# Perceiver layer on one core: retention as a pipeline of tiles, last 65 keys dealt over column tiles, score quads issued ahead of tokens

## The chip, the cores and the metric

One NeuronCore of a Trainium2 chip runs the whole program in one launch. The metric is the device time of one execution in microseconds, the median over runs. PE is the matrix engine (TensorE), PEld its weight loads, DVE VectorE, ACT ScalarE, POOL GpSimd, SP the queue that issues the transfers.

## What is computed

The reference adds three residual layers to x of 16 items x 64 tokens x 256 channels:

```python
x = x + xattn(layernorm(x), ctx)      # 16 heads of 16, 1601 keys an item, int8-like Q and O projections
x = x + retention(layernorm(x))       # below
x = x + moe_ffn(layernorm(x))         # 16 experts, 4 of them a token, and a shared one

# retention, per head n: Q, K turned by position, decay matrix D
Q = apply_xpos(X @ W_Q, sin, cos, scale); K = apply_xpos(X @ W_K, sin, cos, 1 / scale); V = X @ W_V
Y = ((Q @ K.T) * D) @ V
Yn = (Y - mean(Y)) / sqrt(var(Y) + eps) * gn_weight + gn_bias      # over the 16 channels of a head
out = (silu(X @ W_G) * Yn) @ W_O
```

All of it is float32. In this program a plain float32 matmul is issued as two MATMUL instructions with a weight load each; one on operands typed fp32r as one.

## The kernel before

The 1024 tokens are 8 tiles of 128 (two items of 64). The program has four stages, each a block of five instruction streams (one per engine), written out by hand; inside a stage the streams meet at semaphores (`need(engine, name, t)` waits until tile t's signal is there), and every stage ends at a point that all engines reach before any goes on.

**First stage** (up to 56 us): weights are quantized, the queries of all tiles projected (`queries`), the first item's keys and values made.

**Cross-attention** (the block that ends with L947): a tile is 16 slots `u`, a slot is four heads' pair `j` of one half item: 128 rows (2 heads x 64 tokens) by 1601 keys. `tile` of the tensor stream (L751) issues in a slot: the turns (transposes) of the probabilities, groups 0 and 1 (`turn`, L692, 4 key tiles each); the next item's keys (`keys`, L178) and values (`values`, L188); turns of groups 2 and 3 (4 key tiles and the last 65 keys); in slots 4 and 12 `tokens` (L739), which sums the partial products of the item before over the column tiles (`fold`) and turns them to token rows; in slots 8, 10 and 14 `front_pe` (L519), a step of the tile before's output projection or norm; a quad of score products for the next quarter (`scores`, L674); and the value product of the slot before (`pv`, L711). `pv` multiplies 13 key tiles; key tile lt goes to the column tile z = lt % 4, partitions 32z to 32z+31 of a bank, so that four run side by side; the 13th, 65 keys, is alone:

```python
for lt in range(LT):
    rows = LAST if lt == LT - 1 else P
    z = lt % 4
    mm = pe.matmul(bank[32 * z:32 * z + 32, 0:P], vt[s][0:rows, lt, ...], pt[u % 2][0:rows, lt, :], ...)
```

`tokens` and `front_pe` write the bank that `values` of the same slot wrote and wait until ACT has copied those values out (`s_vo`). ACT's slot: `out_copied`, `exp` of the next slot (early, or after `keys_high` where j is 3), three of the four turned groups, `keys_high`, `values_out`, a `front_act` step. DVE's slot: one turned group (L907), `keys_low`, `tokens_out` in slots 4 and 12, the four `masked` operations on the quad's scores (L893), a `front_dve` part. POOL sums heads (`heads_out`) and splits the context.

**Retention** (from L1010): by phases over all eight tiles, each tile with one PSUM bank of its own (`bank_a`). Projection of Q and K for all tiles (L1235); rotation on DVE in pairs of tiles (L1133 to L1143); per tile the turn of Q and K (L1246) and the projection of V and gate; per tile a block-diagonal spread of Q by a 0/1 table `half` (three products on DVE, one on POOL, L1063), scores in two halves of eight heads, one after the other in the same bank (`ret_scores`, L1259), each multiplied with the decay on DVE (L1147), 32 value products (`ret_values`, L1268), and head statistics of six DVE operations (L1153 to L1160) with a root on POOL (L1074). Then, each for all tiles: three DVE products (root, gate times weight, gate times bias, the latter two prepared by POOL in L1079, L1080), turn (L1227), output projection, residual, row norm with POOL's root, turn, router logits, and the high and low parts of the normed tokens for the experts (L1217, L1196). POOL then splits the weights of expert blocks 0 and 1 (L994 to L1002, four operations each); the stage ends when all streams are through.

**Experts** (the last block, `chain_and_experts`): routing on DVE and ACT beside 25 blocks of gate, up and down products.

Of the kernel before, what the change touches and what calls it, by code (L numbers as in the profile page):

```python
# [12 lines left out]
P = 128  # L13
# [26 lines left out]
def perceiver_program(nc, x, ctx_t, mask, wq, wk_t, wv_t, wo, bq, bo_b, bv_b, w_qkvg, w_o, gnw_b, gnb_b,  # L40
                      gate_t, w_gu, w_dn, ident, half_sel, group_sel, fold_sel, cos_t, sin_t, decay, bk, out):
    with ExitStack() as ctx:
# [35 lines left out]
        half = sb(ctx, "half", [P, HH])  # L78
# [9 lines left out]
        gnw, gnb = mask0[:, 2 * C:3 * C], mask0[:, 3 * C:4 * C]  # L88
# [10 lines left out]
        with ExitStack() as ph:  # L99
# [125 lines left out]
            with ExitStack() as first:  # L225
# [37 lines left out]
                def _(sp):  # L263
# [8 lines left out]
                    sp.dma_start(half[:, :], half_sel).then_inc(s_in, 16)  # L272
# [34 lines left out]
                def _(dve):  # L307
# [33 lines left out]
                    dve.wait_ge(s_in, 64)  # L341
# [264 lines left out]
            def _(sp):  # L606
# [21 lines left out]
                for dst, src in ((gnw, gnw_b), (gnb, gnb_b), (cost, cos_t), (sint, sin_t), (dec, decay)):  # L628
                    sp.dma_start(dst, src).then_inc(s_ld, 16)
# [45 lines left out]
            def _(pe):  # L675
# [34 lines left out]
                def pv(n, u, b, project):  # L710
# [40 lines left out]
                def tile(i, first, last):  # L751
                    for u in range(SLOTS):
# [27 lines left out]
                        turn(i, u, 3)  # L780
                        if u % PAIRS == 4 and not (first and u == 4):
# [99 lines left out]
            def _(dve):  # L881
# [40 lines left out]
                def tile(i, first, last):  # L922
                    for u in range(SLOTS):
# [3 lines left out]
                        if not (last and h >= 2):  # L927
                            keys_low(dve, 4 * (h % 2) + j, 9 + n, bank_v[u % 2])
                        if u % PAIRS == 4 and not (first and u == 4):
                            b = 2 * i + u // PAIRS - 1  # L930
                            tokens_out(b, i if u > PAIRS else i - 1, 1 - u // PAIRS, bank_v[(u + 1) % 2])
                        hh, c = (h + 2, 0) if j == 3 else (h + 1, j + 1)
                        if not (last and hh > 3):
                            masked(i, hh, c)
# [11 lines left out]
                for part in range(4):  # L946
# [3 lines left out]
                          o_all, half, half_exp, qt_all, wr, wor, gw, gnw, gnb, cost, sint, dec, s_ld,  # L950
# [3 lines left out]
def chain_and_experts(nc, ctx, sb, sem, ev, need, hold, bank_s, bank_t, bank_x, bank_c, bank_o, ident_f, ident_b,  # L954
                      o_all, half, half_exp, qt_all, wr, wor, gw, gnw, gnb, cost, sint, dec, s_ld,
                      w_gu, w_dn, out):
    with ExitStack() as keep:
# [52 lines left out]
        with ExitStack() as ph:  # L1010
            lanes = range(TILES)

            def lane_sb(name, shape, dt=F32, n=TILES):
                return [sb(ph, f"{name}{a}", shape, dt) for a in range(n)]
# [4 lines left out]
            def halves(ap):  # L1019
                return ap.rearrange("p (k n) -> p k n", k=KC)  # L1020

            def heads(ap):
                return ap.rearrange("p (h d) -> p h d", d=D)


            oc = lane_sb("work", [P, C])
            xn = oc
            yc = [heads(b[:, :]) for b in oc]

            xnt = [qt_all[:, :, a * P:(a + 1) * P] for a in lanes]  # L1030
# [5 lines left out]
            ysq = [b[:, 0:H, :] for b in ra]  # L1036
            gb = [flat(b[:, H:2 * H, :]) for b in rb]

            rqt = lane_sb("ret_q_t", [P, KC, P])
            rkt = lane_sb("ret_k_t", [P, KC, P])  # L1040
            ht, x3s = rqt, rkt
            rqb = lane_sb("ret_q_blocks", [P, KC, 2, HH, N], n=2)
            ret = lane_sb("ret_scores", [P, KC, HH * N], n=2)
            gs = lane_sb("gate", [P, C])
            sc = lane_sb("o_scales", [P, 4])
# [4 lines left out]
            LANE_C = 3  # L1050
# [514 lines left out]
```

## Time and profile before

| | us |
|---|---|
| median of 3 runs | 1185.66 |
| the runs | 1185.0, 1187.59, 1185.66 |
| the profiled execution, its own time | 1187.49 |
| its span, first to last instruction | 1185.7 |

| engine | busy us | share of the span | instructions |
|---|---|---|---|
| PE | 1093.8 | 92% | 10946 |
| PEld | 917.6 | 77% | 10946 |
| DVE | 713.8 | 60% | 1905 |
| ACT | 618.4 | 52% | 1217 |
| POOL | 411.1 | 35% | 432 |

The span holds the instructions; the execution's own time adds 1.8 us around it. The granted clock of PE has two levels, 1.2 and 2.4 GHz; 0.950 is its mean over the span. A busy share is an average over the four stages, whose limits differ, so each stage is read by its own window.

### The profile page before, as it was taken

The page shows a single profiled execution, that of the slowest core. Times are in us where ns is not written, and L with a number is a line of the kernel's source. Part 1 is how long each engine was busy: PE and PEld are TensorE (multiplying, and loading weights), DVE is VectorE, ACT ScalarE, POOL GpSimd, SP SyncE. Part 2 cuts the span into 40 slices and gives each one's busy share as a digit, 9 for nine tenths or more (in the row PEclk, how much of TensorE's full clock was granted, in tenths as well). Part 3 has the DMA queues.
Part 4 walks back from the last instruction along what each step waited for, and adds up shares of the span by engine and source line. Part 5 has one row for each costly group of instructions (what it writes and reads, how often), then busy time and mean ns, then how long its engine had stood idle before and what let it go on. Part 6 is the DMA issues. An engine that isn't in the chain of part 4 may idle for free. (4 is left out here: it accounts for less than half of the span.)

```text
span 1185.7 us, 28616 instructions
## 1 busy us (share of the span) xinstructions
PE 1093.8 (92%) x10946; PEld 917.6 (77%) x10946; DVE 713.8 (60%) x1905; ACT 618.4 (52%) x1217; POOL 411.1 (35%) x432
## 2 busy tenths in 40 slices
PE   3899999999999999999999999975988589999997
PEld 2778888888888888888888888864445378888886
DVE  7665556666666665756656666652558654555554
ACT  1447676766666667766666667663200132222222
POOL 5224143252251332532424315001247324444441
PEclk9879999999999999999999999997976669999999
DMA  6123032031230330312303202020000004434341
GB/s 176 49 57 85 2 85 71 15 89 35 52 89 2 85 77 15 85 40 51 85 2 89 72 15 63 2 74 6 27 1 1 1 14 109 124 93 124 93 124 53
DMA packets 37866, 69.15 MB, mean 58 GB/s; under 512 B 4704, under 2 KB 29280, under 8 KB 37744
## 3 DMA queue, kind: packets, MB, share of 16 engines
q1 hardware_dynamic: 37744, 67.50, 21.0%
q8 instruction: 80, 1.31, 0.5%
q14 instruction: 42, 0.34, 0.1%
HBM read 66.37 MB, written 1.11 MB: 57 GB/s over the span
## 5 line engine op out<-in xcount | busy, mean ns | idle before, releaser
L893 DVE CUSTOM_DVE_ANT_0 probs<-scores,mask 128x384 f32<-128x384 f32 (+1 forms) x384 | 200.5, 572 | 137.7 <-PE attn_out L688 83.2
L706 PE MATMUL turned<-ident_f,probs 128*128 128x128 f32 (+1 forms) x1664 | 234.0, 279 | 15.5 <-ACT probs_t L831 14.3
L706 PEld LDWEIGHTS turned<-ident_f,probs 128*128 128x128 f32 (+1 forms) x1664 | 183.8, 141 | 49.7 <-issue 28.7
L822 ACT ACTIVATE probs<-probs,neg_max 128x1601 f32<-128x1601 f32 x128 | 208.3, 1627 | 14.4 <-DVE neg_max L901 14.4
L831 ACT ACTIVATE probs_t<-turned 128x512 f32<-128x512 f32 (+1 forms) x384 | 171.3, 484 | 19.0 <-PE turned L706 19.0
L639 POOL TENSOR_TENSOR out_masked<-out_copied,group 128x512 f32<-128x512 f32 x32 | 33.3, 1040 | 301.4 <-ACT out_copied L838 301.4
L1386 PE MATMUL turned<-x_high,wgu_parts 128*128 128x512 f32 x400 | 128.7, 403 | 0.8 <-PEq L1010 0.5
L159 POOL TENSOR_TENSOR ctx_parts<-ctx_raw,ctx_parts 128x768 fp32r<-128x768 f32 x64 | 114.8, 1794 | 5.1
L907 DVE COPY probs_t<-turned 128x512 f32<-128x512 f32 x128 | 88.3, 690 | 15.0 <-PE turned L706 13.5
L688 PE MATMUL scores<-keys_hi,queries 32*128 32x384 f32 (+1 forms) x768 | 87.1, 401 | 4.8 <-DVE neg_max_chunks L893 2.5
L185 PE MATMUL kv_proj<-ctx_parts,w_kv 128*128 128x384 f32 x384 | 85.6, 359 | 1.3 <-POOL ctx_parts L159 1.3
L157 POOL CAST ctx_parts<-ctx_raw 128x768 fp32r<-128x768 f32 x64 | 54.6, 853 | 92.8 <-PE kv_proj L196 52.6
L1386 PEld LDWEIGHTS turned<-x_high,wgu_parts 128*128 128x128 f32 x400 | 73.8, 194 | 15.0 <-issue 1.1
L196 PE MATMUL kv_proj<-w_kv,ctx_parts 128*128 128x256 f32 (+1 forms) x630 | 84.6, 282 | 0.0
L196 PE MATMUL chain<-w_kv,ctx_parts 128*128 128x256 f32 x618 | 83.1, 284 | 0.0
L185 PE MATMUL chain<-ctx_parts,w_kv 128*128 128x384 f32 (+1 forms) x360 | 83.0, 365 | 0.0
L196 PEld LDWEIGHTS kv_proj<-w_kv,ctx_parts 128*128 128x128 f32 (+1 forms) x630 | 81.2, 181 | 1.6
L688 PE MATMUL attn_out<-keys_hi,queries 32*128 32x384 f32 (+1 forms) x256 | 82.1, 400 | 0.0
L196 PEld LDWEIGHTS chain<-w_kv,ctx_parts 128*128 128x128 f32 x618 | 81.0, 190 | 0.1
L1415 ACT ACTIVATE acts_high<-acts 128x512 fp32r<-128x512 f32 x44 | 27.8, 632 | 101.8 <-DVE acts L1434 101.8
L1386 PE MATMUL turned<-x_low,wgu_parts 128*128 128x512 f32 x200 | 80.0, 400 | 0.0
L893 DVE CUSTOM_DVE_ANT_0 probs<-attn_out,mask 128x384 f32<-128x384 f32 (+1 forms) x128 | 73.0, 570 | 0.0
(304 smaller groups left out, 2032.5 us busy)
## 6 DMA issues: line engine op xcount, KB each, us to landing
ctx_raw<-in_ctx_t SPq DMA_DIRECT2D x48, 384.0 KB, 3.4
mask<-in_mask SPq DMA_DIRECT2D x32, 400.2 KB, 6.4
ctx_raw<-in_ctx_t SPq DMA_DIRECT2D x16, 450.0 KB, 4.0
wgu<-in_w_gu SPq DMA_DIRECT2D x25, 256.0 KB, 3.9
combine_rows<-combine_rows SPq DMA_DIRECT2D x20, 256.0 KB, 4.0
wdn<-in_w_dn SPq DMA_DIRECT2D x25, 128.0 KB, 3.9
combine_rows<-combine_rows SPq DMA_DIRECT2D x4, 448.0 KB, 3.9
combine_rows<-combine_rows SPq DMA_DIRECT2D x4, 384.0 KB, 3.9
```

The lines of the kernel that those rows point to most:

```text
L157: pool.tensor_copy(cx[c][:, 0], raw[c % 2][:, :, 0:CM[c]]).then_inc(s_hi, 1)
L159: pool.tensor_tensor(cx[c][:, 1], raw[c % 2][:, :, 0:CM[c]], cx[c][:, 0].bitcast(F32), ALU.subtract).then_inc(s_split, 1)
L185: mm = pe.matmul(bank[:, 0:CM[c]], w_kv[:, 0, h, a, m * P:(m + 1) * P], cx[c][:, z, a, :], start=(k == 0), stop=(k == 3 * KC - 1))
L196: mm = pe.matmul(bank[0:rows, C * h:C * (h + 1)], cx[c][:, z, a, at:at + rows], w_kv[:, 1, w, a, :], start=(k == 0), stop=(k == 3 * KC - 1))
L639: pool.tensor_tensor(om[:, :, :, :], oc[m][:, :, :, :], group[:, :].unsqueeze(1).unsqueeze(3).to_broadcast([P, 4, 2, N]), ALU.mult).then_i ...
L688: mm = pe.matmul(bank_4[j][:, 0:CM[c]], qb[s][r, m, z].rearrange("p h n -> p (h n)"), keys_part[r, m, cols], start=(k == 0), stop=(k == 2))
L706: mm = pe.transpose(bank_t[g % 2][0:rows, q * P:(q + 1) * P], sm[(u // 4) % 2][u % 4][:, lt * P:lt * P + rows], ident_f[:, :])
L822: act.activation(sm[m][j][:, :], sm[m][j][:, :], ACT.Exp, bias=nmin[:, m, j:j + 1], scale=-1.0, accum_out=sums[s][:, 4 * m + j:4 * m + j + ...
L831: act.activation(pt[u % 2][0:rows, 4 * g:4 * g + k, :], bank_t[g % 2][0:rows, 0:k * P].rearrange("p (t n) -> p t n", t=k), ACT.Copy).then_ ...
L893: dve.tensor_tensor_reduce(out=sm[m][j][:, CO[c]:CO[c] + CH[c]], in0=bank_4[j][:, 0:CH[c]], in1=mk[s][:, CO[c]:CO[c] + CH[c]], scale=-1.0, ...
L907: dve.tensor_copy(pt[u % 2][:, 4:8, :], bank_t[1][:, :].rearrange("p (t n) -> p t n", t=4)).then_inc(s_td, 1)
L1386: mm = pe.matmul(bank[:, :], wgu_p[b][:, w, g, a, :], x3[:, a, cols], start=(k == 0), stop=(k == 3 * KC - 1))
```

## The change

Three parts. **(1)** `pv` deals the 65 last keys: not one product of 128 query columns in column tile 0, but four of 32 query columns each, product z in column tile z (`tokens` sums the column tiles anyhow). **(2)** In PE's and DVE's slot the score quad and its four `masked` operations stand ahead of `tokens`/`tokens_out`, on PE also ahead of `front_pe`. **(3)** Retention is rewritten as one pipeline over steps: in step k each stream runs its parts in a fixed order, a part that is "b behind" on tile k - b; 15 steps for 8 tiles. Q is spread on ACT while it is copied out, by a two-column table `group` (two copies with a scale per partition) into blocks of two heads; scores are made for a pair of tiles in 32 products of 32 rows over four banks (`bank_j`); the gate is projected turned, for a pair of tiles; head norm is applied ahead of the turn and weight and bias during the copy out of the turn (ACT, a scale and a bias per partition); one DVE product applies the gate; squares are taken on ACT (`Square`); the low parts are made on POOL instead of DVE. The table `half` and its load go; `gnw` and `gnb` shrink to two columns.

```diff
                     bank = bank_v[(u + 1) % 2]
-                    for lt in range(LT):
-                        rows = LAST if lt == LT - 1 else P
+                    for lt in range(LT - 1):
                         z = lt % 4
-                        mm = pe.matmul(bank[32 * z:32 * z + 32, 0:P], vt[s][0:rows, lt, m * P + 32 * j:m * P + 32 * j + 32],
-                                       pt[u % 2][0:rows, lt, :], start=(lt < 4), stop=(lt >= LT - 4), skip_group_check=True)
+                        mm = pe.matmul(bank[32 * z:32 * z + 32, 0:P], vt[s][:, lt, m * P + 32 * j:m * P + 32 * j + 32],
+                                       pt[u % 2][:, lt, :], start=(lt < 4), stop=False, skip_group_check=True)
+
+                    for z in range(4):
+                        mm = pe.matmul(bank[32 * z:32 * z + 32, 32 * z:32 * z + 32],
+                                       vt[s][0:LAST, LT - 1, m * P + 32 * j:m * P + 32 * j + 32],
+                                       pt[u % 2][0:LAST, LT - 1, 32 * z:32 * z + 32], start=False, stop=True, skip_group_check=True)
                     mm.then_inc(s_pv, 1)
...
                         turn(i, u, 2)
                         turn(i, u, 3)
+                        hh, c = (h + 2, 0) if j == 3 else (h + 1, j + 1)
+                        if not (last and hh > 3):
+                            scores(i, hh, c)
                         if u % PAIRS == 4 and not (first and u == 4):
...
                             front_pe(pe, i - 1, {8: 0, 10: 1, 14: 2}[u], bank_v[(u + 1) % 2])
-                        hh, c = (h + 2, 0) if j == 3 else (h + 1, j + 1)
-                        if not (last and hh > 3):
-                            scores(i, hh, c)
```

(`masked` moves ahead of `tokens_out` in the DVE stream in the same way.) The parts of the new retention, as each stream orders them; the number is how many tiles behind:

```python
+ PE   steps((5, head_turned), (1, pair_scores), (0, queries_keys), (3, ret_values), (0, ret_v_proj), (1, pair_gate),
+            (0, rotated_turned), (5, out_proj), (7, logits), (6, normed_turned))
+ DVE  steps((2, decay_rest), (4, square_sums), (5, gated), (1, decay_first), (6, normed), (0, rotate), (3, head_sums),
+            (3, centred), (4, head_normed), (5, residual), (5, moments))
+ ACT  steps((5, head_out), (0, ret_v_out), (1, gate_out), (3, squared), (0, rotated_out), (6, normed_out))
+ POOL for j in range(2): split_weights(pool, j, j, 0)
+      steps((4, head_roots), (7, low_part), (5, row_root))
```


## Rows read from the trace of the kernel before

**Rows 1.** The page: PE's granted clock in 40 slices of 29.6 us; the costliest group.

```profile
PEclk9879999999999999999999999997976669999999
...
L893 DVE CUSTOM_DVE_ANT_0 probs<-scores,mask 128x384 f32<-128x384 f32 (+1 forms) x384 | 200.5, 572 | 137.7 <-PE attn_out L688 83.2
```

**Rows 2.** Windows: us, then PE, PEld, DVE, ACT, POOL busy, PEclk, DMA share, GB/s.

```profile
161.50:256.15 94.65, 93.30 (x1114) 81.24 (x1114) 59.87 (x183) 65.33 (x131) 32.95 (x34) 1.00 0.21 55
...
829.40:956.00 126.60, 102.99 (x768) 61.39 (x768) 82.33 (x185) 19.71 (x58) 59.06 (x64) 0.74 0.02 7
```

**Rows 3.** Timeline of PE, a slot with tokens (start us, us, what, count, idle before).

```profile
376.60 0.71 PE L706 MATMUL turned<-ident_f,probs 128*128 128x128 f32 x5
377.45 1.12 PE L745 MATMUL chain<-fold,out_heads 128*64 128x32 f32 x16
...
378.71 0.45 PE L688 MATMUL scores<-keys_hi,queries 32*128 32x384 f32 x3
...
379.44 1.06 PE L735 MATMUL kv_proj<-probs_t,values 128*32 128x128 f32 x26
```

**Rows 4.** Timeline of ACT in the same slot.

```profile
376.80 0.60 ACT L212 ACTIVATE values<-chain 128x512 f32<-128x512 f32 x1 [0.66 <-PE chain L196]
```

**Rows 5.** Timeline of PE, a value product and the next turn.

```profile
401.46 1.06 PE L735 MATMUL kv_proj<-probs_t,values 128*32 128x128 f32 x26
...
402.25 0.27 PE L735 MATMUL kv_proj<-probs_t,values 65*32 65x128 f32 x1
402.45 1.09 PE L706 MATMUL turned<-ident_f,probs 128*128 128x128 f32 x8
```

**Rows 6.** Timeline of PE, the last slot of an item.

```profile
394.98 0.71 PE L706 MATMUL turned<-ident_f,probs 128*128 128x128 f32 x5
395.62 0.44 PE L688 MATMUL scores<-keys_hi,queries 32*128 32x384 f32 x3
...
396.35 1.06 PE L735 MATMUL chain<-probs_t,values 128*32 128x128 f32 x26
397.60 0.52 PE L706 MATMUL turned<-ident_f,probs 128*128 128x128 f32 x3 [0.18 <-ACT probs_t L831]
```

**Rows 7.** Timeline of PE, a slot with a front product.

```profile
411.63 0.71 PE L706 MATMUL turned<-ident_f,probs 128*128 128x128 f32 x5
412.49 0.39 PE L530 MATMUL chain<-wo_qt,o_int_t 128*128 128x256 bf16 x2
```

**Rows 8.** Timeline of PE in the retention stage.

```profile
838.84 5.31 PE L1235 MATMUL scores<-values,qt_all 128*128 128x512 f32 x12
...
865.95 1.08 PE L1259 MATMUL turned<-ret_q_blocks,ret_k_t 128*64 128x512 f32 x4 [0.86 <-DVE ret_scores L1147]
...
870.86 3.60 PE L1268 MATMUL turned<-ret_v,ret_scores 64*64 64x16 f32 x64
...
889.14 2.04 PE L1268 MATMUL chain<-ret_v,ret_scores 64*64 64x16 f32 x64
```

**Rows 9.** Groups by form, 829.4 to 956 us (busy us, mean ns, idle before).

```profile
L1074 POOL TENSOR_TENSOR gn_stats<-gn_stats,power 128x16 f32<-128x16 f32 x8 | 23.4, 2927 | 0.7
...
L1147 DVE TENSOR_TENSOR ret_scores<-scores,values 128x512 f32<-128x512 f32 x6 | 4.0, 689 | 1.8 <-PE scores L1259 1.8
...
L1159 DVE TENSOR_REDUCE gn_stats<-rotated 128x16 f32<-128x256 f32 x8 | 3.4, 420 | 0.3
...
L1204 ACT ACTIVATE ret_k_t<-scores 128x256 f32<-128x256 f32 x6 | 2.4, 394 | 1.7 <-PE scores L1227 1.7
```

**Rows 10.** Timeline of ACT: table loads.

```profile
849.47 1.28 ACT L1204 ACT_TABLE_LOAD   x1
...
955.96 1.28 ACT L1418 ACT_TABLE_LOAD   x1 [4.06 <-PEq L1010]
```

**Rows 11.** Timeline of POOL: first and last of the eight weight splits' instructions.

```profile
947.54 0.60 POOL L994 CAST wgu_parts<-wgu 128x512 fp32r<-128x512 f32 x1
...
953.58 0.79 POOL L1002 TENSOR_TENSOR wdn_parts<-wdn,wdn_parts 128x256 fp32r<-128x256 f32 x1
```

More of the change, by code:

```diff
@@ L627, in _ @@
                     sp.dma_start(dst, src.rearrange("(k p) n -> p k n", p=P)).then_inc(s_ld, 16)
[L628 removed]
+                for dst, src in ((gnw, gnw_t), (gnb, gnb_t), (cost, cos_t), (sint, sin_t), (dec, decay)):
                     sp.dma_start(dst, src).then_inc(s_ld, 16)
@@ L928, in tile @@
                             keys_low(dve, 4 * (h % 2) + j, 9 + n, bank_v[u % 2])
+                        hh, c = (h + 2, 0) if j == 3 else (h + 1, j + 1)
+                        if not (last and hh > 3):
+                            masked(i, hh, c)
                         if u % PAIRS == 4 and not (first and u == 4):
@@ L1049, in chain_and_experts, with steps @@
             gst = lane_sb("gn_stats", [P, 4, H])
-            LANE_C = 3
-            bank_a = [bank_t[0], bank_t[1], bank_x, bank_c, bank_s[0], bank_s[1], bank_s[2], bank_o]
-            s_step = [sem(f"chain_dve{a}") for a in lanes]
+            bank_a, bank_z, bank_v = bank_t, bank_x, bank_c
+            bank_j = [bank_s[0], bank_s[1], bank_s[2], bank_o]
             blk = ph.enter_context(nc.Block())
+            def steps(*parts):
+                for step in range(STEPS):
+                    for behind, part in parts:
+                        if 0 <= step - behind < TILES:
+                            part(step - behind)
             @blk.sync
@@ new lines, in _, with rotated_out, ret_v_out, gate_out @@
+            @blk.scalar
+            def _(act):
+                def rotated_out(t):
+                    need(act, "qk_turned", t)
+                    for b in range(2):
+                        act.activation(rqb[t][:, :, :, b, :], bank_a[t % 2][:, 0:C].rearrange("p (k s n) -> p k s n", k=KC, s=2),
+                                       ACT.Identity, scale=group[:, b:b + 1])
+                    act.activation(flat(rkt[t][:, :, :]), bank_a[t % 2][:, C:2 * C], ACT.Copy).then_inc(ev("rk_ready"), 1)
+                def ret_v_out(t):
+                    need(act, "v_done", t)
+                    act.activation(rv[t][:, :], bank_v[:, 0:C], ACT.Copy).then_inc(ev("rv_ready"), 1)
+                def gate_out(t):
+                    if t % 2:
+                        return
+                    need(act, "gate_done", t // 2)
+                    act.activation(flat(gt[t // 2][:, :, :]), bank_j[0][:, :], ACT.Silu).then_inc(ev("gate_ready"), 1)
+                def squared(t):
+                    need(act, "yc_done", t)
+                    act.activation(ysq[t][:, :, :], yc[t][:, :, :], ACT.Square).then_inc(ev("ysq_ready"), 1)
+                def head_out(t):
+                    need(act, "h_turned", t)
+                    for k in range(KC):
+                        ins = act.activation(ht[t][:, k, :], bank_z[:, k * P:(k + 1) * P], ACT.Identity, bias=gnb[:, k:k + 1],
+                                             scale=gnw[:, k:k + 1])
+                    ins.then_inc(ev("ht_affine"), 1)
+                def normed_out(t):
+                    need(act, "xn3_turned", t)
+                    act.activation(flat(x3s[t][:, :, :]), bank_v[:, 0:C], ACT.Copy).then_inc(ev("x3s_ready"), 1)
+                    need(act, "x3s_ready", t)
+                    act.activation(x3h[:, :, t * P:(t + 1) * P], x3s[t][:, :, :], ACT.Copy).then_inc(ev("x3h_ready"), 1)
+                steps((5, head_out), (0, ret_v_out), (1, gate_out), (3, squared), (0, rotated_out), (6, normed_out))
@@ L1518, in shape_tables @@
     decay = np.where(n >= m, gammas[None, :, None] ** np.maximum(n - m, 0).astype(f), 0.0).astype(f)
-    return dict(ident=ident, half_sel=half, group_sel=group, fold_sel=fold, cos_t=cos_t, sin_t=sin_t, decay=decay)
+    return dict(ident=ident, group_sel=group, fold_sel=fold, cos_t=cos_t, sin_t=sin_t, decay=decay)
 def kernel(**inputs):
```

416 lines of the change are left out of this document (200 added, 216 removed).

## The prediction

> **What bounds it now.** I read the stages first, by windows. A tile of cross-attention takes 94.65 us and PE is busy for 93.30 of them at full clock [rows 2]: PE is the bound there, its clock shows 9 tenths or more, the 2.4 GHz level, from slice 4 to 27 [rows 1], and whatever leaves its queue shortens the stage unless a wait takes the place. The costliest group is DVE's masking, with 137.7 us idle before it [rows 1]: DVE waits for PE. Retention takes 126.6 us; PE is busy for 103.0, DVE for 82.3, POOL for 59.1, ACT for 19.7, and the clock is 0.74 [rows 2]. No engine fills it: phases alternate, and PE's 103 is stretched by the low clock (the 64 value products take 3.60 us at one level and 2.04 at the other [rows 8]). Then I read PE's timeline slot by slot for the gaps.
>
> **Part 1, the 65 keys.** The 26 instructions of a value product start at 401.46, the last at 402.25, the next turn at 402.45 [rows 5]. Six rounds of four side by side and one pass alone make 7 intervals in 0.79 us: 0.113 each, the same whether four run or one. So the two lone passes take 0.226. Dealt, they are two rounds of four passes over 32 columns. No row has that shape. Nearest from above: `fold`, 32 columns over 64 weight columns, 20 instructions between 377.45 and 378.71 [rows 3], 0.063 each, one after the other; the weight load sets that pace. Half the weight columns and half the streaming should take about half, 0.033, since here both sides shrink. Two rounds: 0.066 (bounds 0.054, the 128-column pass scaled to 32 columns, and 0.126). Saved: 0.16 a slot (0.10 to 0.17). Six more instructions and weight loads are issued; PE's stream runs ahead of the array there, I take them as hidden, and the upper bound of 0.126 stands for them if not.
> The Trainium skill, "TensorEngine Tiling (Array Packing)", section Instruction Overhead, speaks against it: each matmul has about 60 cycles of overhead, one over a single column is as long as one over 60, and tiling should not take from a dimension that is already small. Scaled from 0.113 for 128 columns that would make a round 0.053 and the saving 0.12; `fold` at 0.063 can't tell this from its weight load.
> In which slots does it count? At 397.60 the turn waited for ACT: the value product's last pass starts about 0.79 after 396.35, the turn follows 0.46 later instead of 0.20 [rows 6]. That is the late exponential (ACT: keys, exponential, values, turned group, in a row from the end of the keys product); the chain starts ahead of the change, so slots 7 and 15 keep their length and only wait longer. 14 of 16 slots gain. Seven full tiles give 98 slots; in the last tile, whose second half has no keys and values to make and leans on ACT, I count 8 plus some 2 of the rest. 108 x 0.16 = 17.3 us.
>
> **Part 2, quads first.** Turns end their issue at 377.04 (376.60 + 0.71 less one turn's 0.27 [rows 3, 5]); `tokens` starts at 377.45, 0.41 later, because ACT's values end at 377.40 [rows 4]. Without that wait turn to score takes 0.20 (395.42 to 395.62 [rows 6]). With the quad between, the 0.7 us of scores cover the copy: 0.21 a time, 14 times, 2.9 us. The front product has the same gap (412.07 to 412.49 [rows 7]); but it runs in the same array form as the turns, and between quad and value product it needs one more change of form, 0.09 (0.20 against 0.11 between turns). Slot 8 has no such wait: +0.09; slots 10 and 14: -0.12 each. 0.15 a tile, seven times, 1.0 us. New behind it: `tokens_out` now stands after four masks of 0.57 with some 0.48 pace [rows 1], about 2.1 us later than before, and PE's keys of the next slot wait for it. Mask start 1.1 us after the turns, plus 2.0, plus 0.8 for its two operations: 3.9; PE reaches those keys at 4.0. No stall by 0.1, up to 0.5 if the masks start late (15 times, 7 us, in the range). The DVE operations queued behind it (front part 0, the turned group) are needed 0.5 us later still.
> Cross-attention: 17.3 + 2.9 + 1.0 = 21.2 us less.
>
> **Part 3, retention.** Removed: on DVE three spreads and three of six statistics operations a tile, the gate products and low parts; on POOL a spread and two gate products. Added: on ACT one copy, a square, one bias-and-scale; on POOL the low part. Prices at full clock: a pass of 512 columns 0.44 (5.31 / 12 [rows 8]), so 0.22 for 256 and 0.11 for 128; DVE 0.69 for 512 elements, 0.42 for 256; ACT 0.39; POOL's head root 2.93 [rows 9]; a hand-over 0.05 [rows 4] plus 0.16 by which a PE record outlasts its issue. Pair scores: 64 instructions over 128 columns, eight tiles (four row groups, two column halves) side by side if they overlap as the two column halves do in [rows 8] (4 passes of 512 in 1.08, not 1.77): 8 rounds of 0.11, 0.9 and 0.1 for the form; alternately 1.8.
> A full step then costs PE: 0.22 (head turn) + 1.77 (Q, K) + 2.04 (values) + 0.88 (V) + 0.44 (turn) + 0.88 (output) + 0.44 + 0.22 (logits, turn) = 6.9, plus 1.0 (scores, even steps) or 1.77 (gate, odd). DVE: decay 1.38, rotation 0.69 + 0.42 + 0.33 + 0.69, six of 0.42, statistics 0.6, small waits 0.6: about 7.4. ACT about 4.1, POOL about 4.9 (root, low part, row root). PE leads, but a step also has inner waits: the turn of Q and K waits for the rotation 2.2 us after its projection; pair scores wait for ACT's three copies (1.5 after the turn, covered only once output and head turns stand between); values wait for the last decays.
> Step by step in us, start to start on PE: 6.5 (the first projection partly at the low clock, since the single-file stretch before it has pulled slice 28 down to 7 tenths [rows 1]), 4.9, 7.3 (1.5 for the copies, 1.5 for the rotation), 7.1, 7.9, 8.3, 8.2, 8.9: 59.1 for steps 0 to 7. Then there are no projections, and DVE sets the pace: steps 8 and 9 6.6 and 6.0; 10 and 11 5.5 and 6.0, each with POOL's 2.93 root in the middle; the last tile's remaining chain (turn, gate, output, residual, moments; row root, turn; two copies, low part) 3.9 + 2.0 + 1.5 = 7.4: 31.5. I add 3 for PE's low clock in steps 8 to 10, where it is half idle (values 3.60 for 2.04), and 0.3 for the end. 94 us against 126.6: 32.6 less. The other side of the bounds: 80 if the waits overlap, 129 below.
> POOL's weight splits (from 947.54 to 954.37, 6.8 us [rows 11]) move to the head of the stage, where POOL is free until step 4, some 26 us in. No cost; behind the last low part they would have been naked, as the stage's end waits for all streams (ACT is free and starts its load only at 955.96 [rows 10]). The smaller tables and the missing `half` load save transfers that nobody waits for: 0. The router reads another bank: 0.
>
> **Sum.** -21.2 - 32.6 = -53.8. The profiled execution (1187.5 of its own, span 1185.7) lies 1.8 above the median; 1187.5 - 53.8 = 1133.7, and the median 1185.7 - 53.8 = 1131.9. I say 1133.
>
> **Rivals.** Differences under 0.2% (2.4 us) can't be told from none.
> (a) The forecast, 1120 to 1146: 0.52.
> (b) A short matmul's floor: round 0.053, gain 0.12 a slot. 108 x 0.04 = 4.3 back: 1137. 0.10. (The page named above says it.)
> (c) PE's gain in attention is eaten by ACT: its turned groups end 0.3 to 0.4 us ahead of need in late slots, so little more than 0.16 is to be had; if chains as in [rows 6] rule everywhere, 17 come back: 1150. For it: that gap. Against: most slots show none. 0.10.
> (d) The clock stays at 1.2 GHz in the pipeline. Steps 0 to 7 go to some 94, the end to 35: 129, and the total to 1169. For it: 0.74 now [rows 2], and the value products sit in the low stretches. Against: in steps 1 to 7 PE has work nearly always, half of it dense projections. 0.10.
> (e) `Square` is not in the table set of the gate's function: two loads of 1.28 [rows 10] per pair of tiles, ACT's, 10 us, all of it on the copies' path at worst: 1143. In the trace Copy runs in either set; Square is not shown. The Trainium skill, "ScalarE: Activation LUTs", section on table sets, names relu, copy, identity and abs as filler of every set and leaves Square open; no row decides. 0.05.
> (f) Retention shorter, 80 us: 1119. 0.05.
> (g) The deal doesn't do what it says: four products of one slot run one after another, 8 x 0.063 = 0.50 for 0.226, +35 instead of -17: 1185. Against: four do run side by side in [rows 5]. 0.03.
> (h) Slower: the step's in-order queues lock, PE waiting for DVE's whole step and the reverse: 8.2 + 7.4 = 15.6 a step for steps 0 to 7, 125 + 31.5 = 156, total about 1194. It turns slower than before from 14.8 a step. For it: every tile now needs each engine twice or more in each step, and two banks serve Q and K. Against: each wait's source is issued a step or several products earlier. 0.05.
> Faster 0.92, same 0.03, slower 0.05. The range 1116 to 1157 leaves out (d), (g), (h): 0.18.
>
> **What would show it.** Right: `pv` with 32 instructions, its last two rounds under 0.04 apart; a tile of attention at about 91.8 us; `tokens` 0.9 us after the turns with no 0.41 gap; retention 94 us, steps of 8 to 9 us with PE above 85% busy at full clock; no third table load before the end of retention. Wrong: a tile above 94 (c or g), `tokens_out` delaying the next keys, retention's clock at half level over steps 2 to 7 (d), steps above 10 us with PE and DVE busy in turn (h).

## The result, and the profile after

The changed kernel takes 1142.53 us (median of 4 runs, 1139.1 to 1143.83) against 1186.4 for the kernel before (4 runs): ratio 0.9615, interval 0.9591 to 0.9639. That is 43.9 us less, where the prediction's sum said 53.8. Its range, 1116 to 1157, holds the time; the point, 1133, lies 9.5 us below it. Each stage below is read from one profiled execution: attention differs by up to 1 us, retention and the experts' stage by up to 2.8, between executions of the same code. The profiled execution took 1143.5 us, its span is 1141.7.

The page of the changed kernel, the same rows as [rows 1] (a slice is 28.5 us here):

```profile
PEclk9879999999999999999999999999799599999999
...
L895 DVE CUSTOM_DVE_ANT_0 probs<-scores,mask 128x384 f32<-128x384 f32 (+1 forms) x384 | 200.4, 572 | 142.9 <-PE scores L686 74.8
```

PE is still the bound of attention (DVE's masking idles more, 142.9 for 137.7 us). There are fewer slices below 9 in retention (7 and 5 tenths, where there were 7, 7, 6, 6 and 6). The windows of the same two stretches as [rows 2], a tile of attention and retention, in the same columns:

```profile
163.00:255.20 92.20, 91.12 (x1211) 81.55 (x1211) 59.99 (x180) 65.62 (x130) 32.96 (x34) 1.00 0.21 57
811.00:910.30 99.30, 82.70 (x992) 63.09 (x993) 54.38 (x121) 29.72 (x78) 43.49 (x48) 0.83 0.03 9
```

A tile is 2.45 us shorter (94.65 to 92.20), retention 27.3 (126.6 to 99.3); DVE has 28 us less work there, POOL 15.6. The span divides like this (us; from PE's first turn to the last value product, to the first retention product, to the first expert product, to the end):

| | before | after | difference | forecast |
|---|---|---|---|---|
| up to the first turn | 69.2 | 70.2 | +1.0 | 0 |
| attention | 744.8 | 725.9 | -18.9 | -21.2 |
| between | 15.5 | 14.9 | -0.6 | 0 |
| retention | 126.7 | 99.3 | -27.4 | -32.6 |
| experts | 229.5 | 231.4 | +1.9 | 0 |

The first line is scatter: that stage is the same in all kernels of this study, and takes 68.1 to 70.2. Three differences from the forecast are left to explain: 2.3 us in attention, 5.2 in retention, 1.9 in a stage that the change does not touch.

PE's timeline over a value product, the counterpart of [rows 5], shows the dealt passes:

```profile
302.46 0.86 PE L732 MATMUL kv_proj<-probs_t,values 128*32 128x128 f32 x24
303.13 0.25 PE L736 MATMUL kv_proj<-probs_t,values 65*32 65x32 f32 x8
303.31 0.33 PE L704 MATMUL turned<-ident_f,probs 128*128 128x128 f32 x1
```

In the instruction records the last full round starts at 303.026, the first dealt round at 303.135, the second at 303.169 and the turn at 303.312. So the dealt rounds start 0.034 apart, which is what I estimated (0.033). The prediction made 0.053 of the Trainium skill, "TensorEngine Tiling (Array Packing)", Instruction Overhead, by taking its 60 cycles for 60 of this type's columns; this trace does not agree with that reading. Taken as cycles of 2.4 GHz the page's figure is 0.025 us, an estimate that 0.034 does not contradict.

A slot with tokens, PE's timeline (turns, quad, tokens, value product), then DVE's (the last mask and the token operations):

```profile
370.14 0.71 PE L704 MATMUL turned<-ident_f,probs 128*128 128x128 f32 x5
370.78 0.44 PE L686 MATMUL scores<-keys_hi,queries 32*128 32x384 f32 x3
...
371.50 1.12 PE L747 MATMUL chain<-fold,out_heads 128*64 128x32 f32 x16
372.45 0.38 PE L749 MATMUL chain<-sums,ident_f 128*64 128x8 f32 x4
372.76 0.86 PE L732 MATMUL kv_proj<-probs_t,values 128*32 128x128 f32 x24
```

```profile
373.15 0.55 DVE L895 CUSTOM_DVE_ANT_0 probs<-attn_out,mask 128x384 f32<-128x384 f32 x1
...
373.74 0.26 DVE L916 RECIPROCAL rtok<-chain 64x16 f32<-64x16 f32 x1
374.10 0.43 DVE L919 TENSOR_TENSOR o_all<-chain,rtok 64x256 f32<-64x256 f32 x1
```

The quad follows the last turn's issue (370.14 + 4 x 0.11) by 0.20, and the values' copy, for which tokens waited before, ends under its cover (at 370.94). The token operations end at 374.53, and the keys of the next slot start behind them, 1.06 us after its turns; in the slot after it there is no such wait, and it is 0.85:

```profile
373.62 1.09 PE L704 MATMUL turned<-ident_f,probs 128*128 128x128 f32 x8
374.68 1.30 PE L184 MATMUL chain<-ctx_parts,w_kv 128*128 128x384 f32 x6
...
379.45 1.09 PE L704 MATMUL turned<-ident_f,probs 128*128 128x128 f32 x8
380.30 0.95 PE L184 MATMUL kv_proj<-ctx_parts,w_kv 128*128 128x384 f32 x4
```

Retention, step 10 of the pipeline (counted from 0): PE's timeline, and DVE's behind it.

```profile
889.48 1.49 PE L1150 MATMUL scores<-mask,ret_q_blocks 128*128 128x256 f32 x3
890.76 3.43 PE L1170 MATMUL attn_out<-mask,ret_k_t 128*128 128x16 f32 x16
894.03 0.67 PE L1160 MATMUL chain<-ident_f,rotated 128*128 128x128 f32 x2
```

```profile
892.02 0.39 DVE L1221 TENSOR_REDUCE gn_stats<-rotated 128x16 f32<-128x256 f32 x1
896.36 0.42 DVE L1230 TENSOR_TENSOR ret_q_blocks<-ret_q_blocks,gate_t 128x256 f32<-128x256 f32 x1 [3.96 <-ACT ret_q_blocks L1277]
```

The router's logits of four tiles stand in one block, 3.43 us at the low clock, ahead of the turn that ACT, and then DVE, wait for. PE's granted clock is 1.0 from 814.5 to 879.4 and then 0.5, the 1.2 GHz level, for 34.1 us.

The experts' beginning: PE's two waits, and SP's and POOL's timeline around the second.

```profile
922.84 0.60 PE L1402 MATMUL kv_proj<-ident_f,combine 128*16 128x128 f32 x4 [3.81 <-DVE combine L1508]
```

```profile
944.51 0.79 PE L1413 MATMUL turned<-x_high,wgu_parts 128*128 128x512 f32 x1 [2.18 <-POOL wgu_parts L998]
```

```profile
935.31 0.34 SPq L1362 DMA_DIRECT2D combine_rows<-comb  x1
937.24 0.34 SPq L986 DMA_DIRECT2D wgu<-in_w_gu  x1
```

```profile
942.10 0.61 POOL L996 CAST wgu_parts<-wgu 128x512 fp32r<-128x512 f32 x1 [10.54 <-DMA wdn<-in_w_dn]
942.78 1.59 POOL L998 TENSOR_TENSOR wgu_parts<-wgu,wgu_parts 128x512 fp32r<-128x512 f32 x1
```

SP issues the load of the fourth expert's weights (937.24) only behind the store of the router's table, for which it waits (935.31); POOL's split of them into two parts starts at 942.10, 31.8 us into the stage, 19.3 behind PE's turn of the router's weights (922.84), and 4.9 behind the issue of the load. The same in the kernel before:

```profile
984.50 0.34 SPq L984 DMA_DIRECT2D wgu<-in_w_gu  x1
987.74 0.61 POOL L994 CAST wgu_parts<-wgu 128x512 fp32r<-128x512 f32 x1 [8.95 <-DMA wdn<-in_w_dn]
```

There it is 31.6 us into the stage, 18.5 behind the turn, but 3.2 behind the issue. PE waits 2.18 us where it waited 0.30. Of these 1.9 us, 0.8 are PE's coming sooner (19.5 us behind the turn for 20.3), and 1.1 the split's ending later (21.5 for 20.4): the second transfer of the load, for which POOL waits too, landed 4.3 us behind its issue and 2.6 in the kernel before.

### The profile page after: what moved, and what is told of

It reads as the page before. It is cut to its first block and busy times, and to the rows that moved or that the text cites. A ratio compares the mean times of both kernels' runs of the same rounds, so it can differ in the third digit from the quotient of the medians.

```text
span 1141.7 us, 30521 instructions
## 1 busy us (share of the span) xinstructions
PE 1055.8 (92%) x11938; PEld 921.1 (81%) x11938; DVE 687.8 (60%) x1841; ACT 630.0 (55%) x1237; POOL 395.4 (35%) x416
## 3 DMA queue, kind: packets, MB, share of 16 engines
q8 instruction: 88, 1.44, 0.5%
## 5 line engine op out<-in xcount | busy, mean ns | idle before, releaser
L895 DVE CUSTOM_DVE_ANT_0 probs<-scores,mask 128x384 f32<-128x384 f32 (+1 forms) x384 | 200.4, 572 | 142.9 <-PE scores L686 74.8
L704 PE MATMUL turned<-ident_f,probs 128*128 128x128 f32 (+1 forms) x1664 | 232.8, 278 | 18.7 <-ACT probs_t L833 17.5
```

Of the source, the lines that this page charges most:

```text
L704: mm = pe.transpose(bank_t[g % 2][0:rows, q * P:(q + 1) * P], sm[(u // 4) % 2][u % 4][:, lt * P:lt * P + rows], ident_f[:, :])
L895: dve.tensor_tensor_reduce(out=sm[m][j][:, CO[c]:CO[c] + CH[c]], in0=bank_4[j][:, 0:CH[c]], in1=mk[s][:, CO[c]:CO[c] + CH[c]], scale=-1.0, ...
```

## The experiments

**The parts one by one.** The first run is the kernel before with the deal alone, the diff of the value product (lines 730 to 738 of the changed kernel); the second with the quad's calls moved up on PE and its masks on DVE (lines 783 to 785, 931 to 933); the third the changed kernel with both undone.

> The kernel before with the deal of the last 65 keys alone (order of quads and tokens and the old retention kept). Theory: in the changed kernel the last full round of a value product is followed by the first dealt round after 0.109 us, by the second after 0.034 and by the next turn after 0.143: 0.286 in all, against 0.42 before, so 0.135 a slot where PE sets the pace. 14 slots of 16 in seven tiles and some 10 in the last, 108 x 0.135 = 14.6 us less, a tile of attention 1.8 to 1.9 us shorter; slots 7 and 15 unchanged. Rival, my forecast's size: 0.16 a slot, 17.3 us less. Rival, a reader that waits later takes it back: under 8 us. Retention and experts as before, within 1 us.

> The kernel before with the score quad ahead of tokens and front products (on PE, and its masks ahead of them on DVE), the value product and retention as before. Theory: slots 4 and 12 lose 0.22 each, slots 10 and 14 some 0.2 each (their extra gain over the ordinary slots in the changed kernel was 0.2), slot 8 gains 0.1 in length, slots 5 and 13 lengthen by 0.15 and 0.07 since the next keys wait for the token operations behind the masks: 0.44 + 0.4 - 0.1 - 0.22 = 0.5 a tile, 4 us less in all. Rival, my forecast's terms: 2.9 + 1.0 = 3.9 with slots 5 and 13 unchanged and slots 10 and 14 at -0.12. The two give the same total and differ in slots 5, 10, 13 and 14. Rival: the waits only move, under 1 us.

> The changed kernel with the old value product and the old order of quads and tokens: the new retention alone. Theory, parts are independent: attention as before (slot 0 to the last value product 744.8 us), retention 99 us against 126.6, the time 25 to 27 us under the kernel before. Rival: the part of the gain seen in the changed kernel hangs on how attention ends (the clock that PE enters with), then retention differs from 99.3 by over 2 us. The experts' stage, 1.8 longer in the changed kernel at dips of the clock that the kernel before has elsewhere: if the new retention causes it, it is 231 to 232 us here again and 229 to 230 in the two runs without it.

Slots of a full tile (median of six tiles, us) in the traces, ten of the sixteen:

| slot | 0 | 4 | 5 | 7 | 8 | 10 | 12 | 13 | 14 | 15 | tile |
|---|---|---|---|---|---|---|---|---|---|---|---|
| before | 4.74 | 7.24 | 5.82 | 5.47 | 4.86 | 6.39 | 7.25 | 5.76 | 6.44 | 5.52 | 94.67 |
| deal alone | 4.61 | 7.12 | 5.72 | 5.51 | 4.72 | 6.27 | 7.11 | 5.62 | 6.30 | 5.50 | 92.83 |
| quad alone | 4.74 | 7.02 | 5.82 | 5.47 | 4.96 | 6.20 | 7.02 | 5.77 | 6.23 | 5.50 | 93.93 |
| changed kernel | 4.61 | 6.89 | 5.84 | 5.51 | 4.83 | 6.04 | 6.88 | 5.69 | 6.11 | 5.47 | 92.22 |

Deal alone: 1173.44 us, ratio 0.9863 (0.9842 to 0.9884); attention 729.7, 15.1 less, a tile 1.84. The theory holds: 0.10 to 0.17 in each slot but 7 and 15, 0.135 on average. The retention stage did not stay within 1 us, though: 133.4 in this trace.

```profile
814.90:948.20 133.30, 110.78 (x768) 66.70 (x768) 83.21 (x185) 19.81 (x58) 59.87 (x64) 0.69 0.02 7
```

The same 768 products, DVE with the same work within a microsecond, and the clock at 0.69 instead of 0.74: the old retention's length hangs on when the clock is granted, and moves by 7 us with it (125.8 in the next run's trace).

Quad alone: 1184.21 us, ratio 0.9955 (0.9936 to 0.9974); attention 739.1, 5.7 less, a tile 0.74 where 0.5 was expected. Slot 8 is 0.10 longer and slots 10 and 14 some 0.20 shorter as the theory said; but slots 5 and 13 do not lengthen here. The stall of the keys is of neither part: it appears when the deal's shorter value product brings PE to the keys 0.13 earlier than the token operations allow. 15.1 + 5.7 = 20.8 apart, 18.9 together.

New retention alone: 1160.99 us, ratio 0.9754 (0.9731 to 0.9778). Attention 744.3, retention 98.8: the new retention takes the same time behind either attention. The experts' stage is 233.1 here (231 to 232 expected), and 228.1 and 228.6 in the two kernels with the old retention (229 to 230 expected), so its length follows the new retention. Which of the many changes inside the new retention brings how much of the 27 us was not run apart.

**The logits' block.** A tile's logits go into the second half of the bank that takes V, one tile a step:

```
-    if t == 3: pe.wait_ge(ev("ret_ready"), 2 * TILES)
-    for a in range(4) if t == 3 else range(t, t + (t > 3)):
-        need(pe, "x3s_ready", a)
+    need(pe, "x3s_ready", t)
+    if t == 0: need(pe, "rv_ready", TILES - 1)
...
-            mm = pe.matmul(bank_j[3][:, a * E:(a + 1) * E], ...
+            mm = pe.matmul(bank_v[:, C + t * E:C + (t + 1) * E], ...
```

> The changed kernel with the router's logits of a tile in the unused half of the V bank, one tile a step from step 7 on, in place of the first four tiles in one block of step 10 (the bank of the scores is free only then). Theory, the block of 3.4 us at the 1.2 GHz level in PE's queue ahead of the turns that POOL's and DVE's chain waits for is what made step 10 last 11.0 us instead of some 5.5 to 6: three of its four tiles leave (2.6 us), steps 7 to 9 take them for 0.4 to 0.9 us each in waits; step 10 comes to about 8.4 us, retention to 96.5 to 98, the time 1.3 to 3 us under the changed kernel's, ratio to before about 0.960. Rival: the length of step 10 is the clock's and POOL's root chain, step 10 stays above 10 us and the time is unchanged. Rival: the logits in steps 7 to 9 lengthen them by as much, the time is unchanged though step 10 is shorter.

1141.52 us, ratio 0.9603 (0.9581 to 0.9625), not to be told from 0.9615 by the whole time. In the trace the block is a quarter:

```profile
891.00 0.87 PE L1169 MATMUL chain<-mask,ret_k_t 128*128 128x16 f32 x4
```

From one head turn to the next, steps 8 to 10 took 6.6, 7.2 and 11.0 us in the changed kernel and 6.3, 8.3 and 8.5 here. With the block cut step 10 is shorter by the 2.6 us expected; but steps 7 to 9 together are 1.2 longer, as the second rival said. Retention is 97.9, 1.4 less. That gain is small against the clock's: the changed kernel's retention stands untouched in three later runs and takes 99.3, 98.1 and 97.0 us there, and with the block in place step 10 lasts 8.8 in the last of them, where the clock was up for 3.4 us of it. Only against the traces in which the clock stayed low for the same 34.1 us (99.3, 99.3, and 98.8 behind the old attention) is it 0.9 to 1.4.

**The clock in the late steps.** Idle products wherever PE waits:

```
+    def filler(place):
+        def part(step):
+            for _ in range(FILL.get((place, step), 0)):
+                pe.matmul(bank_a[1][:, :], wr[:, 0, 0:P], wr[:, 0, 0:2 * C], start=True, stop=True)
...
```

> The changed kernel with 27 idle products (512 columns, into the bank of the odd tile's projection, read by nobody) in PE's queue where PE waits in steps 8 to 13 of retention: 3 behind step 8's normed turn, 4 behind step 9's head turn, 17 in the steps 9 to 12, 3 to 4 in front of each long wait, and 4 in step 13. Theory, the clock falls to the 1.2 GHz level at 68 us of the stage because PE idles there, and what follows runs at half pace to 102 us: value products 3.1 for 2.04 (twice), the logits' block 3.4 for 1.7, turns and output products 2.0 for 1.1 a step (4 steps): some 7 to 8 us; with the fillers the granted clock stays at 1.0 to the experts, retention comes to 92 to 95 us, the time 4 to 7 us under the changed kernel's. Rival, the late steps are set by the chain over ACT, DVE and POOL (a root of 2.93 a tile, copies, residual, moments): the clock stays up but the stage loses under 2 us. Rival, fillers are themselves in the way, or the clock falls in spite of them: no change, or up to 3 us longer.

1141.79 us, ratio 0.9621 (0.9596 to 0.9646). The windows of the whole stage, and of it from 68 us on:

```profile
809.00:909.80 100.80, 94.32 (x1047) 64.19 (x1047) 54.06 (x121) 30.09 (x78) 43.55 (x48) 0.97 0.03 9
877.20:909.80 32.60, 32.13 (x238) 20.11 (x236) 11.49 (x31) 7.43 (x19) 16.64 (x20) 1.00 0.01 1
```

The clock stays up (1.00 in the second window, where the changed kernel has 0.53), so with PE kept busy it does not fall here; in the changed kernel PE was busy for 1.44 of the 3.9 us before the fall. Yet the stage is 1.5 us longer. Each filler lasted 0.86 us, not 0.43: a 512-column product in this type is two instructions of 0.43. With PE busy for 32.13 of 32.60 us they were themselves the bound. Half as long:

> The fillers again, at half their length and at the same places (256 columns, whose two passes take 0.43 us; the 512-column ones took 0.86 each, twice what was meant, so that step 9's four held the value products back by 2.8 us), 6 in step 12 and 2 in step 13. Theory of the clock: with the clock at 1.0 throughout and no value product held back, step 9 costs 6.4, step 10 6 to 7, steps 11 and 12 4.5 to 5 each, retention 91 to 94 us, and the experts' first block starts at full clock and takes 11.2 instead of 13.3 to 14.8; the time falls by 7 to 10 us under the changed kernel's, ratio to before 0.953 to 0.956. Rival, the late steps are bound by POOL's roots and the hand-overs, clock or not: retention stays above 97 us and only the experts' first block gains, 2 to 3 us. Rival, so short fillers no longer keep the clock up: as the changed kernel.

1135.08 us, ratio 0.9554 (0.9527 to 0.9581), clear of the changed kernel's 0.9615. Retention 95.7, 3.6 less than in the changed kernel's trace, but 1.2 less than the 97.0 of the same code in its best; the experts' first block 11.13 us for 13.32, the second 8.54 for 10.08. Mixed: the whole time came out as expected, the places did not. Retention missed its 91 to 94, since head turns still follow one another by 6.9, 8.7 and 5.2 us in steps 9 to 11, and the clock did not stay up throughout:

```profile
885.80:889.20 3.40, 3.40 (x62) 3.27 (x60) 1.26 (x3) 0.42 (x1) 3.23 (x4) 1.00 0.02 5
889.20:896.10 6.90, 6.90 (x23) 5.81 (x23) 3.41 (x8) 1.61 (x4) 5.13 (x7) 0.51 0.00 0
```

It fell to the 1.2 GHz level for 6.8 us behind 3.4 us in which PE's rows have no gap (value products of 16 columns, the output product, the first of the logits), so an idle PE just ahead is not the only thing that the fall can follow. The experts' stage, entered at full clock, gave the larger part, 5.2 us.

**The load behind the router's table.**

```
 for j in range(2, JT):
-    load_weights(sp, j, j % 2)
+    if j != 3:
+        load_weights(sp, j, j % 2)
     if j == 2:
+        load_weights(sp, 3, 1)
         sp.wait_ge(ev("combine_ready"), 2)
```

> The changed kernel with the load of the fourth expert's weights issued ahead of the wait for the router's table on SP's queue (it stood behind it, though its buffer is free since retention). Theory: in the changed kernel the third expert block lasts 10.8 us and the fourth 10.0 (8.9 and 8.6 before), since the fourth's weights land 31.8 us after the stage's start in both kernels while PE is there earlier; PE idles for 2.2 us and the clock then falls to half for 3.4 us, worth another 1.5. Issued early, the split is ready, blocks three and four take 8.5 to 9, the experts' stage 227.5 to 228.5 instead of 231.4 and the time falls by 3 to 4 us, ratio to before about 0.958. Rival, the block waits for POOL's split, which starts no earlier since it also waits for PE's second block: the wait stays and the time is unchanged. Rival, the clock's fall after it is not of that idle time: 2.2 us go and the fall of 3.4 us stays.

1138.63 us, ratio 0.9592 (0.9565 to 0.9618), by the whole time not to be told from 0.9615. POOL's split now starts at 23.9 us of the stage (from 907.7), long before PE's fourth block begins at 941.2:

```profile
931.59 0.61 POOL L996 CAST wgu_parts<-wgu 128x512 fp32r<-128x512 f32 x1 [1.02 <-PE turned L1415]
```

Blocks three and four take 8.45 and 8.45 us instead of 10.80 and 9.97, PE does not wait and the clock does not fall there. The stage is 229.1, not 228: the first block took 14.80 for 13.32, with the clock low for its first 4.8 us (3.2 in the changed kernel's trace) and again from 919.4. Theory right in its places, 3.9 us of blocks against the changed kernel's trace. But its size hangs on the execution: in the runs of the logits and of the token operations, where the load stands as in the changed kernel, PE waited 1.48 and 0.89 us there with no fall of the clock behind, and the two blocks took 18.7 and 18.1. Against these the load ahead is worth 1.2 to 1.8.

**The token operations.** DVE calls them before the third mask instead of behind the fourth:

```
 for j in range(4):
+    if between and j == 2:
+        between()          # tokens_out(b, ...)
```

> The changed kernel with the token operations of DVE between the second and the third mask of the quad instead of behind the fourth. Theory: slots 5 and 13 did not get shorter with the change (5.84 and 5.69; with the deal alone 5.72 and 5.62) because the keys wait for the token operations; placed between, they end 1.1 us earlier, slots 5 and 13 fall to 5.72 and 5.62 and slots 4 and 12 stay at 6.89: 0.19 a tile, 1.4 us in all, too little for the whole time to show, but to be seen in the slots. Rival, slots 5 and 13 wait for something else (the keys' bank, ACT's copy): they stay. Rival, the last two masks come 0.8 us later and the next quad waits: slots 5, 6 or 13 get longer.

1141.11 us, ratio 0.9607 (0.9582 to 0.9633). Slots 5 and 13: 5.72 and 5.63, those of the deal alone (5.72, 5.62); slots 4 and 12 6.89 and 6.88, all others within 0.01. Theory right, a tile at 92.07 and attention at 724.6, 1.3 less; the whole time is too coarse for it.

**The router's turn.** The load ahead, and the turn of the router's weights moved:

```
-    if isinstance(j, int) and j == 1:
-        pe.wait_ge(ev("cw_ready"), 1)
-        ...
     for n in range(NB):
         ...
+        if isinstance(j, int) and j == 1 and n == 0:
+            pe.wait_ge(ev("cw_ready"), 1)
+            ...
```

> The load issued ahead, as in the run before, and PE's turn of the router's weights behind the first half of the second expert block instead of ahead of it. Theory: PE stands 2.5 to 3.8 us in front of that turn, waiting for DVE's router operations, in every kernel here, and a fall of the clock for 3.4 to 6.8 us follows; with 4.2 us of products in between the wait is gone, the second block takes 8.6 to 9.2 instead of 10.1, the first 11.2 to 12.5 (its end holds the wait), the experts' stage 223 to 226 us, 5 to 8 under the changed kernel's, ratio to before 0.954 to 0.957. Rival, DVE's router operations then hold the first half's own gated products back by as much: the wait moves and 1 us or less is gained over the load alone (ratio 0.9592).

1135.4 us, ratio 0.957 (0.9543 to 0.9596); the experts' stage is 223.3 us. PE's wait for DVE is 0.55 where it was 3.81:

```profile
922.84 0.60 PE L1416 MATMUL kv_proj<-ident_f,combine 128*16 128x128 f32 x4 [0.55 <-DVE combine L1510]
```

The two first blocks take 19.1 us together (8.6 and 10.5, since the turn now stands in the second) instead of 23.4, and 25.0 in the run with the load alone. From 913.5 on the clock does not fall until the last product. The theory's total holds, and the rival falls. Retention is 99.3 again with its 34.1 us at the low level.

**All together.**

> All together in one kernel: logits a tile a step, half-length fillers, load of the fourth expert ahead, token operations between the masks, router's turn later. If the parts add, 1.4 (logits, less as the block is short at full clock, so 0.5) + 8 (fillers) + 3 (load) + 1.4 (token operations) + 4 (turn, less where the fillers already raised the clock in the first block) = 14 to 17 us under the changed kernel, about 1127, ratio to before 0.947 to 0.950. Rival, the gains are the same microseconds of the clock counted twice: 8 to 10 us, ratio 0.953 to 0.955.

1128.52 us (1126.6 to 1131.81), ratio 0.9499 (0.9474 to 0.9525): the fastest of all, 1.2% under the changed kernel by the two ratios, about 14 us. The ratio is at the upper end of the expected 0.947 to 0.950 and its interval ends below the rival's 0.953: the parts add up, 10 of the 14 us in the experts' stage. Retention is 95.5, experts 221.2, a tile 92.05. In DVE's timeline stands a wait at the end of retention:

```profile
897.60 0.93 DVE L1236 TENSOR_TENSOR retained<-retained,gn_stats 128x256 f32<-128x256 f32 x1 [2.79 <-POOL gn_stats L1307]
898.46 0.41 DVE L1245 TENSOR_TENSOR o_all<-o_all,scores 128x256 f32<-128x256 f32 x1
```

PE waits 2.50 us for this row, and DVE 2.79 for POOL's root of 2.91. Step 10 takes 6.0 us here for 8.7 with the fillers alone, but step 11 takes 6.6 for 5.2 with this wait in it, the steps behind it 0.8 more, with the clock at half for 3.4 us from 899.6, and steps 7 and 8 0.5 more. So retention is no shorter than with the fillers alone; how much of that is POOL's root is not shown. The residual behind this row comes late too, since DVE works in order; another order on DVE and POOL was not tried. This execution also had the clock at half for 10.2 us in attention's last tile, which took 3 us more than in the changed kernel's trace; the medians do not hang on it.

## Why the prediction was right, and where it was not

**Part 1, the deal: right, its size a little large.** The rounds are 0.034 apart (0.033 said), slots 7 and 15 did not move, 14 slots gained. But a slot gained 0.135 on average and not 0.16. The sum took each of two passes down from 0.113 to 0.033, 0.08 twice. The first did (0.113 to 0.034); the second is the interval to the next turn, which holds the change from the tiled form to the full array too, and that shrank from 0.20 to 0.143, by 0.057. 15.1 us measured alone against 17.3.

**Part 2, the quads: right, with the stall that I took at 0.** Alone 5.7 us where I had 3.9: tokens 0.22 (0.21 said), slot 8 +0.10 (+0.09), slots 10 and 14 -0.20 (-0.12 said, as if the extra change of form that I charged there were not paid). Apart the two parts give 20.8 where the sum said 21.2: that is luck, one being 2.2 too large and the other 1.8 too small. The line "No stall by 0.1, up to 0.5" failed for slot 5 and partly 13: it was worked out with the value product as it is, not as part 1 makes it. The token operations end 3.95 us behind the turns (3.9 said), but PE, 0.13 sooner through its value product, could start the keys at 3.89 and not at 4.0. Together the two lose 1.9 us, of which the keys' wait is 0.19 a tile, 1.3 (shown by the slots of the run with the token operations between the masks); where the other 0.6 lie is not shown.

**Part 3, retention: steps 0 to 7 right, the end mis-sized.** On PE they took 58.6 us (59.1 said), with the ACT copies (1.25 and 1.56) and the rotation (1.38 and 1.31) as waits where I had them at 1.5, and the scores in 1.1 us (1.0). ACT loads no second table for `Square` beside the gate's function, so rival (e) falls: this is the only load in retention,

```profile
820.64 1.28 ACT L1268 ACT_TABLE_LOAD   x1
```

The failing step is "steps 8 and 9 6.6 and 6.0; 10 and 11 5.5 and 6.0 ... 31.5. I add 3 for PE's low clock". It measured 40.7 (869.6 to 910.3) for 34.8. Two things were missing: the four-tile block of logits in step 10 (I had priced logits at 0.44 a step; in one block at the low clock they are 3.43, and DVE waited 3.96 behind them), and a clock that stays low to the end and into the experts, not for three steps. The runs give the sizes: 2.6 us off step 10 with the block cut, 0.9 to 1.4 off retention; 1.2 to 3.6 with the clock up for most of the late steps. The two overlap, and with both the stage still takes 95.5, 1.5 above the forecast's 94: that part stays open. How long the clock stays low is not the program's alone: the same retention had it low for 34.1 us in two executions, and it came up for 3.4 us in between in one and twice in another, which took 98.1 and 97.0.

**What the forecast left out: the experts.** I had counted nothing behind retention. On SP's queue the fourth expert's weights stand behind the router's table, and in all nine traces with this order POOL's split of them starts 17.6 to 19.9 us behind PE's turn of the router's weights. The changed kernel's first two blocks are 1.4 us shorter than before (23.4 for 24.8), but the third and fourth are 3.3 longer (20.8 for 17.5): a wait of 2.18 us for 0.30, and a fall of the clock. Together that is the +1.9; the run with the load ahead takes the two down to 16.9. The stage is 228.1 to 229.5 in the three traces with the old retention and 230.3 to 233.1 in the four with the new one and nothing else moved here. Not the earlier PE alone makes the wait: the second transfer landed 2.6 to 2.7 us behind its issue in the three traces with the old retention and 3.3 to 4.3 in the six with the new one, and why is not shown.

Rivals (b) and (g) fall by the rounds' 0.034, though (b)'s gain of 0.12 a slot is nearer to the measured 0.135 than mine; (c) by the tile of 92.2, (d) by the clock of 1.0 from 814.5 to 879.4, (f) by the 99.3 us, and (h) by steps of 7.3 on average up to step 7.

## What to carry to other kernels

Work off the path is work in a queue: price a block where it stands, at the clock of its stretch, and ask who is queued behind it (a tile's logits were priced at 0.44, hidden; four tiles in one block at the 1.2 GHz level were 3.4 ahead of a turn). Price two edits of one loop together, since one can eat the slack that makes the other free. And follow a gain past the end of its stage: look for the next event that another chain dates, such as a load issued behind a wait on SP's queue, and move it before counting the gain. Where the clock comes and goes, one trace of a stage is one draw: compare it with other traces of the same code before a difference of 1 or 2 us is given to an edit.

## What was not expected of the hardware

PE's waits are paid twice when the clock falls behind them. 2.18 us of idle at 944.51 went with 3.4 us at the 1.2 GHz level, 3.81 at 922.84 with 3.4; with the waits gone these stretches ran at 2.4 GHz. It need not fall: in both runs with fillers a wait of 2.08 us at the same place left it at 2.4 GHz. Idle products into a free bank kept the clock up for the whole late part of retention at 0.86 us each, and for all but 6.8 us of it at 0.43; only the shorter ones made the kernel faster.

POOL's low part holds DVE up. The same DVE operation took 0.42 us when POOL's low part was over and 0.94 when it ran:

```profile
875.14 0.73 POOL L1308 TENSOR_TENSOR x_low<-ret_k_t,x_high 128x256 fp32r<-128x256 f32 x1
```

```profile
875.21 0.94 DVE L1225 TENSOR_TENSOR retained<-retained,gn_stats 128x256 f32<-128x256 f32 x1 [0.51 <-POOL gn_stats L1296]
...
889.80 0.42 DVE L1225 TENSOR_TENSOR retained<-retained,gn_stats 128x256 f32<-128x256 f32 x1
```

The Trainium skill, "SBUF — State Buffer", section on SBUF's two separate sides, says that a DVE operation with two SBUF inputs and a POOL operation that reads SBUF share a port pair, and that whoever comes second is fully blocked. Here that fits in the main: DVE's operation starts 0.07 behind POOL's, and from 875.21 to POOL's end at 875.87 is 0.66; 0.94 less 0.66 leaves 0.28 of the 0.42 that it takes alone. But DVE's addition with two SBUF inputs at 848.44 took its usual 0.69 inside POOL's power operation (846.37, 2.90 us, 16 columns), so here a POOL operation did not hold the port for all the time that the profile gives it. The long form of 0.94 stands at 867.14, 875.21 and 882.12, and I had not priced the low part's move to POOL at more than POOL's own time.
